# Four graph layers on one core: GpSimd's upper mask ahead of its subtraction, the lower mask and the sums a chunk later, the third layer's first half finished in single steps

## The diff under test

Six things are moved; no instruction is added, taken away or made another size.

1. `LO_LAG` from 5 to 6 and `SUM_LAG` from 6 to 7: DVE's lower mask and PE's sums take a chunk that is one older.
2. POOL's upper mask stands ahead of its subtraction in each iteration.
3. ACT's first logarithm, `log_plus(c-2)`, stands ahead of the Relu of chunk c; the second stays behind it.
4. Third layer, first pass: PE `best_turned(1)` and `shift_rows(1)` a step earlier, DVE `shift_of(1)` a step later, `widen(1)` two earlier, ACT `row_2_of(1)` two earlier.
5. Third layer, second pass, DVE: `weigh`, `add_negative` and `variance` of the first half are cut into eight calls, one after each of the steps j = 3 to 10 (they stood after 5 and 7), and `features_3(0)` stands after 12 (was 9).
6. There ACT's calls stand after 0, 5, 10, 13 (were 1, 6, 8, 12) and PE's at steps 18, 29, 31 (were 19, 27, 30).

```diff
-W_LAG, LO_LAG, SUM_LAG = 4, 5, 6
+W_LAG, LO_LAG, SUM_LAG = 4, 6, 7
...
                     nc.gpsimd.tensor_tensor(ring["dist"][c % R], ring["dist"][c % R], ring["inv_s"][c % R],
                                             ALU.mult).then_inc(S["un_ready"], 1)
-                if 1 <= c <= NCH and not on_vector(c - 1):
-                    ... atn - dist, then_inc atn_ready
                 if W_LAG <= c < NCH - LATE + W_LAG:
                     ... w_up = w * mask8, then_inc wup_ready
+                if 1 <= c <= NCH and not on_vector(c - 1):
+                    ... atn - dist, then_inc atn_ready
...
                     inverse_root(c0 + (k - 1), (k - 1) % R)
+                    log_plus(c0 + (k - 2), (k - 2) % R)
                     distance(c0 + k, k)
-                    logarithms(c0 + (k - 2), (k - 2) % R)
+                    log_minus(c0 + (k - 2), (k - 2) % R)
...
-                if u == 10:
+                if u == 9:
                     best_turned(1)
-                if u == 12:
+                if u == 11:
                     shift_rows(1)
-                if u == T + 3:
+                if u == T + 2:
                     sums_turned(0)
-                if u == T + 11:
+                if u == T + 13:
                     features_turned(0)
-                if u == T + 14:
+                if u == T + 15:
                     h3_product(0)
...
-                if j == 10:
+                if j == 11:
                     shift_of(1)
-                if j == T - 1:
+                if j == 13:
                     widen(1)
...
+                if j == 3:
+                    weigh_sums(0)
+                if j == 4:
+                    weigh(0)
                 if j == 5:
-                    weigh(0)
+                    add_positive(0)
+                if j == 6:
+                    add_negative(0)
                 if j == 7:
-                    add_negative(0)
+                    mean(0)
+                if j == 8:
+                    centred(0)
+                if j == 9:
+                    squares(0)
+                if j == 10:
                     variance(0)
-                if j == 9:
+                if j == 12:
                     features_3(0)
```

More of the change, by code:

```diff
@@ L361, in inverse_root, with log_plus @@
                                      scale=-0.5).then_inc(S["invs_ready"], 1)
-            def logarithms(b, slot):
+            def log_plus(b, slot):
                 act.wait_ge(S["un_ready"], b + 1)
@@ L381, in _ @@
                     inverse_root(c - 1, c - 1)
+                if c >= 2:
+                    log_plus(c - 2, c - 2)
                 distance(c, c)
                 if c >= 2:
-                    logarithms(c - 2, c - 2)
+                    log_minus(c - 2, c - 2)
             with act.Fori(R, NCH - NCH % R, R) as c0:
@@ L395, in _ @@
                     inverse_root(c - 1, (c - 1) % R)
+                log_plus(c - 2, (c - 2) % R)
                 if c < NCH:
                     distance(c, c % R)
-                logarithms(c - 2, (c - 2) % R)
+                log_minus(c - 2, (c - 2) % R)
             for chunks, a, b in ((LAST_BANK, 0, NC - 1), (NCH, NC - 1, NC)):
@@ L1129, in exponent, with weigh_sums @@
                     .then_inc(S["z_ready"], 1)
-            def weigh(h):
+            def weigh_sums(h):
                 a = slice(h * HT, (h + 1) * HT)
@@ L1138, in weigh @@
                 step(dve.reciprocal(st[:, 0, a], st[:, 0, a]))
+            def weigh(h):
+                a = slice(h * HT, (h + 1) * HT)
                 step(dve.tensor_tensor(xc[:, a, :].rearrange("p (c k) f -> p k c f", c=2),
@@ L1149, in add_negative, with mean, centred, squares @@
                 step(dve.scalar_tensor_tensor(xs[:, a, :], sq[:, a, :], -1.0, xs[:, a, :], ALU.add, ALU.add))
+            def mean(h):
+                a = slice(h * HT, (h + 1) * HT)
+                step(dve.tensor_reduce(st[:, 0, a], xs[:, a, :], X, ALU.add))
+                step(dve.tensor_scalar(st[:, 1, a], st[:, 0, a], -1.0 / D, None, ALU.mult))
+            def centred(h):
+                a = slice(h * HT, (h + 1) * HT)
+                step(dve.tensor_tensor(xc[:, a, :], xs[:, a, :], over_features(st[:, 1, a], HT), ALU.add))
+            def squares(h):
+                a = slice(h * HT, (h + 1) * HT)
+                step(dve.tensor_tensor(sq[:, a, :], xc[:, a, :], xc[:, a, :], ALU.mult))
             def variance(h):
                 a = slice(h * HT, (h + 1) * HT)
-                centre(xs[:, a, :], a)
+                step(dve.tensor_reduce(st[:, 0, a], sq[:, a, :], X, ALU.add))
                 dve.tensor_scalar(st[:, 2, a], st[:, 0, a], 1.0 / D, LN_EPS, ALU.mult, ALU.add)\
```

24 lines of the change are left out of this document (15 added, 9 removed).

## What the kernel has to compute

```
h = relu(layernorm(x));  x = x + L1(h, adj)     # second layer: hyperbolic message passing
    u  = mobius_add(-x_i, x_j);  un = clip(norm(u), 1e-7, 1 - 1e-5)
    v_i = sum_j mask[i,j] * (2/lambda(x_i)) * arctanh(un) * u/un
    out = mobius_add(x, tanh(lambda*|v|/2) * v/|v|)
h = relu(layernorm(x));  x = x + L2(h, adj, W, a)   # third layer: graph attention
    Wh = h @ W;  e = leaky_relu((Wh@a1)_i + (Wh@a2)_j, 0.2)
    out = elu(softmax(where(adj > 0, e, -9e15)) @ Wh)
h = relu(layernorm(x));  x = x + L3(h, adj, weight, bias)   # fourth: mean of neighbours, linear
```

## The kernel as it stood

| | us |
|---|---|
| median of 3 runs (599.14 to 610.21) | 599.43 |
| the profiled execution | 600.27 |
| its span, first to last instruction | 598.5 |
| mean granted TensorE clock in it | 0.882 of 2.4 GHz |

### Its profile

One profiled execution on the slowest core, in us unless ns is written; L12 is line 12 of the kernel. 1 busy time (PEld: TensorE's weight loads), 2 busy tenths in 40 slices (PEclk: granted clock), 3 DMA queues, 4 the chain that ended last, 5 costly groups with the idle time before them and its releaser, 6 DMA issues.

```text
span 598.5 us, 5879 instructions
## 1 busy us (share of the span) xinstructions
PE 435.0 (73%) x2156; PEld 207.7 (35%) x2156; DVE 395.1 (66%) x561; ACT 270.6 (45%) x354; POOL 178.6 (30%) x139
## 2 busy tenths in 40 slices
PE   0445668999999996687877868691171497989977
PEld 0211112233333335243554545471161211212577
DVE  6669996941101045699888676867859996585555
ACT  0365653620000013788777475733149682544200
POOL 5230662510000003397898667730100000000000
PEclk9988886999999998779998887886595698998989
DMA  5993000000000000000000000000000000000001
GB/s 186 424 423 136 1 1 0 1 0 1 0 1 1 0 1 0 1 1 2 1 0 1 1 0 1 0 1 1 0 0 1 0 0 1 0 2 0 1 1 36
DMA packets 7482, 18.35 MB, mean 31 GB/s; under 512 B 5280, under 2 KB 5408, under 8 KB 5408
## 3 DMA queue, kind: packets, MB, share of 16 engines
q1 hardware_dynamic: 7456, 18.00, 7.7%
HBM read 17.47 MB, written 0.52 MB: 30 GB/s over the span
## 4 chain that ended last, share of the span: by engine, by line
PE 46%; DVE 28%; POOL 11%; issue 7%; ACT 5%; DMA 1%; SPq 1%; ACTq 0%; POOLq 0%; DVEq 0%
PE ps L536 19%; DVE big L1097 6%; PE ps L740 4%; PE ps L798 4%; DVE rowmax L893 4%; POOL big L251 4%; POOL big L259 4%; POOL big L246 3%; PE ps L636 3%; PE ps L731 2%; DVE ps L1127 2%; PE ps L744 2%; PE ps L517 2%; PE ps L485 2%; PE ps L496 2%
## 5 line engine op out<-in xcount | busy, mean ns | idle before, releaser
L636 PE MATMUL ps<-big,feat 128*66 128x128 f32 (+3 forms) x368 | 74.6, 360 | 30.5 <-POOL big L259 30.5
L536 PE MATMUL ps<-big,ht 128*64 128x512 f32 x384 | 84.3, 594 | 0.0
L636 PEld LDWEIGHTS ps<-big,feat 128*66 128x66 f32 x368 | 50.9, 159 | 62.3 <-POOL big L259 42.5
L421 ACT ACTIVATE big<-ps,st 128x1024 f32<-128x1024 f32 x32 | 35.7, 1116 | 43.0 <-PE ps L731 43.0
L246 POOL TENSOR_TENSOR big<-big 128x512 f32<-128x512 f32 x34 | 48.8, 1437 | 11.2 <-ACT big L360 11.2
L485 PE MATMUL ps<-idf,feat 128*64 128x128 f32 (+1 forms) x64 | 12.2, 356 | 53.2 <-DVE feat L851 25.6
L1127 DVE SCALAR_TENSOR_TENSOR ps<-big,st 128x1024 f32<-128x1024 f32 x32 | 41.1, 1292 | 14.7 <-ACT big L421 14.3
L918 DVE TENSOR_TENSOR ht<-ps,st 128x512 f32<-128x512 f32 x6 | 4.2, 692 | 69.5 <-PE ps L549 69.5
L233 POOL TENSOR_TENSOR big<-big,mask 128x1024 f32<-128x1024 f32 x16 | 34.8, 2191 | 44.1 <-ACT big L302 44.0
L326 ACT COPY rounded<-ps 128x512 f32<-128x512 f32 x8 | 4.7, 586 | 89.7 <-PE ps L536 89.6
L625 PE MATMUL ps<-big 128*128 128x512 f32 (+3 forms) x92 | 41.0, 552 | 5.4 <-DVE big L1023 5.2
(11 more groups left out here) (222 smaller groups left out, 797.3 us busy)
## 6 DMA issues: line engine op xcount, KB each, us to landing
big<-in_adj_t SPq DMA_DIRECT2D x16, 1024.0 KB, 20.7
xs<-in_x SPq DMA_DIRECT2D x1, 512.0 KB, 4.2
out<-xs SPq DMA_DIRECT2D x4, 128.0 KB, 2.0
idf<-in_ident SPq DMA_DIRECT2D x1, 64.0 KB, 3.7
w_sb<-in_w SPq DMA_DIRECT2D x1, 32.0 KB, 2.2
bias_sb<-in_bias SPq DMA_DIRECT2D x1, 32.0 KB, 4.5
sel_sb<-in_sel SPq DMA_DIRECT2D x1, 2.0 KB, 2.5
wkq<-in_w_k SPq DMA_DIRECT2D x1, 2.0 KB, 2.3
```

The lines of the kernel that those rows point to most:

```text
L421: nc.scalar.activation(p_ring[u % R2].rearrange("p (b c) -> p b c", b=2), z_bank(u), ACT.Exp, bias=st[:, 17, j:j + 1]).then_inc(S["pe_read ...
L536: last = nc.tensor.matmul(ps[h * D:(h + 1) * D, 6 + n % 2, :], src, attn[:, j, c * CH:(c + 1) * CH], start=(j == 0), stop=(j == T - 1))
L636: return nc.tensor.matmul(ps[0:AUG, bank, (i % TC) * P:(i % TC + k) * P], src, w, start=first, stop=True, skip_group_check=True)
```

## On the chip

New time over old: 0.971, so faster.

The changed kernel takes 581.69 us (median of four runs, 581.27 to 586.53), the kernel before on the same chip 600.44 (599.14 to 610.21). The ratio is 0.971, with a 95% interval of 0.965 to 0.978. It is one of means, and leaves out the execution of 610.21 us, which was in a slower state than the others. By the medians the change is faster by 19 us, by these means by 17. The forecast was 580.3. The total came out close, which is in part luck: stretches in which nothing was moved gave 2.6 us of it, two terms that were put at nothing were not nothing, and the experiments show that two of the six moves cost time.

What follows compares the result with a forecast made beforehand. No engine was full in the second layer; a ring of waits through all four bound it, worsened by PE's falling clock. Terms 10.0 + 1.3 + 4.3 + 3.5 = 19.1 us less gave a 580.3 us median; range 572 to 592.

Steps and rivals of the forecast that it cites:

- The ring: Second layer's chunk loop: a chain of waits through all four engines, 4.07 us a chunk; the change opens it twice.
- the fourth chunk: Second layer's loop: where DVE makes the subtraction itself, both its operations queue behind POOL's; 5.47 us against 3.97 in plain chunks.
- I take 4.25 us: Second layer's loop: mean time per chunk after the change, from 4.65; bounds 3.95 and 4.35, giving 10.0 us less.
- when POOL is a little behind, W gets in ahead of U: Second layer's loop: DVE's W (L1019) then precedes POOL's multiplication U, shortening the iteration; used to take 4.25 us.
- rival (b): Second layer gains nothing, through clock falls or DVE waiting for POOL operations; only the third layer's 7.8 us come, 591.6; chance 0.15.
- ACT's logarithm ahead of the Relu: Second layer's loop: the 0.7 us logarithm is hidden and costs nothing while POOL is not more than 2.5 us late.
- rival (d): Slower: POOL falls so far behind that ACT's logarithm holds the Relu, 5.6 us a chunk, 615 us; chance 0.03.
- The loop's beginning I leave at nothing: Start of the second layer's loop: no gain or cost, since PE is not waited for there.
- The end of the loop: Second layer, behind the last D (DVE's difference): 1.3 us less, bounds 3 less and 1 more.
- The first pass: Third layer: PE's stand for the next exponent and slow work behind it go; 4.3 us less, bounds 3 and 4.7.
- The second pass: Third layer: DVE's work cut into eight pieces fits between exponents, removing PE's 3.40 us stand; 3.5 us less, bounds 1.5 and 5.
- (a): Second layer's loop reaches the shared path's limit, 3.95 to 4.0 us a chunk, total 573 us; chance 0.15.

## Afterwards

### Why the prediction came out, and where it missed

**The ring, and W and the fourth chunk behind it: right, and shown.** Neither wait of the earlier trace rows is left. The plain chunk is 3.97 us, as taken from the earlier trace rows. The fourth was given as 5.47 and is between 5.08 and 5.68 in the loop. W takes 1.60 us where U runs. The loop gave 8.8 us for a forecast of 10.0 (bounds 7.5 and 17.5).

**The term that was mis-sized is "I take 4.25 us".** It came out at 4.30, in the upper part of its bounds, 3.95 to 4.35. The step behind it failed: "when POOL is a little behind, W gets in ahead of U". It does so under the old orders (4.05 with the lags alone), but under the new ones POOL is on time, so that W nearly always waits for U. I had counted POOL's order as a second opening of the ring, and given neither order a price in the sum. The lags suffice, and the orders cost 6.1 us of the loop: 107.48 against 101.36. That a mask closer behind the multiplication speaks against the change was weighed in rival (b), and it took back part of the gain (0.21 us a chunk where that order is added to the lags), though not all.

**ACT's logarithm ahead of the Relu, "cost nothing": wrong.** Added to the lags it costs 0.30 us a chunk, and 2.7 us ahead of the 9th D. The argument looked at DVE's P and at the wait for POOL, and it held there: rival (d) did not happen. It did not ask what an earlier or later logarithm does to the moment at which POOL's operations start against W.

**"The loop's beginning I leave at nothing": wrong by 1.2 us.** It is the sum of two effects: the lags give 1.3 (26.2 us against 27.5), the orders take 2.4 (28.6 against 26.2), most of it ACT's.

**The end of the loop: 1.3 us forecast, 0.3 measured.** I summed PE's work and let it run on from 2.8 us behind the last D. PE is busy only 13.4 of the 18.2 us. It lasts 18.2 us, where about 17 was the sign given. As I read it, the last masks hold PE up, since DVE and POOL wait for each other there too; no run tested this. Changed kernel, DVE, then POOL:

```profile
381.51 1.73 DVE L1019 TENSOR_TENSOR big<-big 128x512 f32<-128x512 f32 x1
...
383.28 1.47 DVE L1026 TENSOR_TENSOR big<-big 128x512 f32<-128x512 f32 x1
...
386.76 0.68 DVE L1019 TENSOR_TENSOR big<-big 128x512 f32<-128x512 f32 x1
```

```profile
382.65 3.37 POOL L254 TENSOR_TENSOR big<-big,mask 128x512 f32<-128x512 f32 x3
```

**The first pass: 4.3 us forecast, 4.9 measured,** a little over the upper bound of 4.7. The stall and the slow gather went as said. The 0.4 us set against it for the new places did not show. The sign "no wait of PE for an exponent over 1 us" was not met: at the second exponent, ahead of all that was moved, PE still stands 1.46 us (1.54 before).

**The second pass: 3.5 us forecast, 3.5 measured.** The pieces just fit, with stands of 0.39 and 0.75 us at two of the three steps named (20 and 24), in place of the one of 3.40. Together they are 1.1 us, where 1.5 had been worked out. The third layer's part alone has the same passes, 82.99 us.

**The rivals.** (a), 3.95 us a chunk, was within reach of this kernel, but not with these orders and every fourth subtraction on DVE: the sums' lag alone has 3.93. (b) got one thing right: W and the subtraction wait for a POOL operation in most chunks. Its other half did not come: the granted clock stayed at 0.98. Of the total, 2.6 us lie in stretches without a moved instruction; without them the terms make 16.4 us instead of 19.1. That the spans differ by 19.0 is therefore luck.

**Open.** Why the stretches ahead of the second layer's loop, between the layers and behind the third layer, and the old passes, differ by 2.6 to 4 us between kernels that leave them alone, and how late POOL has to be for the shortest loop.

### What to carry to other kernels

Where two engines take turns on one path, moving an operation a few tenths of a microsecond earlier can put it just ahead of the other engine's and cost that engine the length of a whole operation, although no semaphore ties the two. So open a ring across engines by a lag alone first, measure, and add each reordering by itself. This was seen where the engine that was held up was the full one. Where an engine looks full, subtract the busy time of the operations that contend from the loop's length: if the remainder is the same in every version, the difference lies inside those instructions.

### What the runs showed of the hardware

- A DVE operation with two inputs in SBUF takes 0.68 us when it is not held up (386.76 in the fence of the loop's end), but 1.60 when it starts 0.22 us behind a POOL operation of 1.27 us, and ends 0.55 us behind it. One that starts later in the POOL operation is shorter by as much: in the kernel before, W at 308.70 takes 1.06 us, and it too ends 0.55 us behind POOL's, the upper mask that ends at 309.21.

```profile
308.70 1.06 DVE L1019 TENSOR_TENSOR big<-big 128x512 f32<-128x512 f32 x1
```

  It works the other way round too. In the changed kernel's fourth chunk the subtraction L260 of POOL starts while W runs (283.94 to 285.40), and takes 1.72 us instead of 1.27:

```profile
284.81 1.72 POOL L260 TENSOR_TENSOR big<-big 128x512 f32<-128x512 f32 x1
```

  The Trainium skill says in SBUF — State Buffer, section Who interferes with whom, that a DVE instruction with two SBUF inputs contends with a GpSimd instruction that reads SBUF, and that issue order decides who blocks; these lengths agree.
- The profile counts this blocking as busy time. In the loop W and the subtraction are busy for 47.1 us after and 31.1 before, for the same 31 instructions.
- Products that do nothing can shorten a loop: with some 130 more on PE the loop was 7.4 us shorter, and the granted clock stood at 1.00 all through it.
